# Routed experts in a gated two-layer block: experts' numbers kept in twelve tensor-engine registers, and fewer waits in the tile loop

## The chip, the cores and the metric

The kernel runs on one core of a Trainium2 chip. The metric is the device time of one execution in microseconds. Before the change three executions took 471.23, 474.80 and 475.62 us, a median of 474.8. One more execution was profiled; all rows of the trace are from it.

## The reference

The input is x of 4 batches x 256 tokens x 256 columns, in fp32. Four blocks follow each other, each added to x through a tanh gate: cross attention with a sigmoid gate, a feed-forward block with ternary weights, cross attention with int8-like rounding, and the mixture of experts, in which the change lies:

```
combine = top-4 of softmax(x @ gate_w.T) over E = 16 experts, renormalised
shared  = (silu(g) * u) @ shared_down.T * sigmoid(x @ shared_gate_vec.T)     # 704 hidden columns
for each expert e:  h = silu(x @ gate_e.T) * (x @ up_e.T)                    # 176 hidden columns
                    sparse += (h @ down_e.T) * combine[:, e]
out = x + tanh(g_ffn[1]) * (shared + sparse)
```

The kernel does not run every expert on every token: it sorts the 1024 x 4 token copies by expert.

## The kernel before, in words

The program is written engine by engine; each engine's instructions stand in a fixed order, and semaphores are waited for by hand (`wait_ge(name, count)`). There is no planner around the change.

Routing gives each token copy a place in a DRAM buffer `xs`, so that each block of 128 rows ("tile") belongs to one expert. With padding there are NT = 47 tiles. GpSimd scatters the rows to `xs` with 32 indirect DMAs (line 728). Meanwhile the tensor engine computes the shared expert in NSH = 12 chunks (`gate_or_up`, `shared_down`, lines 1822 to 1838), which the vector engine (`shared_product`, `shared_low`) and the scalar engine help along. Behind the first chunk the vector engine makes the table of the tiles' experts (`tile_compare`, lines 1387 to 1393): a comparison, a sum over 16 columns, and one operation that limits it to 15 and writes 47 integers, `eti`.

Then comes the tile loop. Matrices are split in a high and a low fp16 part, so each product takes three matmuls. For tile i there are, on the tensor engine:

- `gate_up(i, e)`, lines 1890 to 1892: six matmuls of 352 columns into bank i % 2. The weights `we` of all experts lie in SBUF; the place of expert e is worked out in a register ahead of the matmul that reads there (four `FUSED_REGOPS`, shown as ISA in the order below).
- `hidden_columns(i)`, lines 1902 to 1904: three transposes of the hidden rows.
- `tile_down(i, e)`, lines 1919 to 1923: five matmuls of 256 columns, with four `FUSED_REGOPS`.

One turn of the loop issues gate_up(i + 1), the load of expert i + 2 (`value_load`, line 1935: a `TENSOR_LOAD` from SBUF into a register, a range check in `FUSED_REGOPS` and `SEQ_ASSERT`), hidden_columns(i - 1) and tile_down(i - 2). The scalar engine runs per turn `tile_silu` of i + 1 (line 976), `evac_out` of i - 2 (line 991, out of PSUM, scaled by the routing weight) and `tile_high` of i + 1 (line 983). The vector engine runs `evac_hidden` of i - 1 (line 1551, the transposed rows), `tile_product` of i + 1 (line 1524) and `tile_low` of i + 1 (line 1544); after two of its turns `combine` (lines 1531 to 1539) reads routing weights and rows' places that came with the rows. GpSimd scatters each output tile to DRAM `ys` (line 733).

Rows reach SBUF by transposing DMAs of SyncE, one for two tiles (line 570, `transpose_rows`), into a ring of eight tiles; `row_load(i)` names the semaphore and the count of tile i's. The semaphores of the loop: `g_psum` gate_up done, `silu_done`, `h32_done` product done, `hh_done` high part done, `hl_done` low part done, `ht_psum` transposes done, `ht_evac` their copy done, `d_psum` down done, `out_evac` output tile copied.

After the loop SyncE reloads the outputs of each token's four copies, vector engine and GpSimd add them, and the result is stored.

Of the kernel before, what the change touches and what calls it, by code (L numbers as in the profile page):

```python
# [26 lines left out]
F32, BF16, F16, I32 = mybir.dt.float32, mybir.dt.bfloat16, mybir.dt.float16, mybir.dt.int32  # L27
ALU, ACT, AX = mybir.AluOpType, mybir.ActivationFunctionType, mybir.AxisListType
# [9 lines left out]
E, EI, SI = 16, 176, 704  # L38
# [5 lines left out]
NT = (B * S * TOP + E * (P - 1)) // P  # L44
# [8 lines left out]
NSH = 2 * NS  # L53
# [2 lines left out]
HALF = B * S // 2  # L56
VW = 2 * HD + 2
MAGIC = 12582912.0
GROUPS = ((0, T - TPB), (T - TPB, T))
NEG = 1.0e30  # L60
XS, WS, HS = 256.0, 256.0, 16.0
# [32 lines left out]
def flamingo_kernel(nc, x, ctxT, mask_col, mask_row, gates, proj0, proj1, rows, cols, w1, w2, router, experts,  # L94
                    const32, neg_sel, ident16, spread, out):
    es = ExitStack()
    with es:
# [140 lines left out]
        wTl = wT1[:, :, :, :].rearrange("p w k n -> p (w k n)")  # L238
        oh = wTl[:, 0:NT * E].rearrange("p (i e) -> p i e", i=NT)
        etf = wTl[:, 752:752 + NT]  # L240
        eti = wTl[:, 799:799 + NT].bitcast(I32)
        cwt = wTl[:, 940:940 + NT]
        own = wTl[:, 846:846 + NT]
        padded = wTl[:, 893:893 + NT]
# [192 lines left out]
        def row_load(i):  # L437

            return ld_xs[i // 2 % NXP], 16 * (i // 2 // NXP + 1)
# [302 lines left out]
        def _(act):  # L742
# [96 lines left out]
            def route_exp(g):  # L839

                t = slice(*GROUPS[g])
                act.wait_ge(z_done, 2 * g + 2)
# [160 lines left out]
        def _(dve):  # L1003
            v = nc.vector
# [9 lines left out]
            def step(ins):  # L1014

                qc[0] += 1
                ins.then_inc(qsmall, 1)
                dve.wait_ge(qsmall, qc[0])
# [368 lines left out]
            def tile_compare():  # L1387

                done(v.memset(ge[:, :, 0:1], 1.0))
                step(v.tensor_tensor(ge[:, :, 1:GV], c32[:, C_TB:C_END].unsqueeze(2).broadcast_to([P, NT, E]),  # L1390
                                     scan[:, 0, E:2 * E].unsqueeze(1).broadcast_to([P, NT, E]), ALU.is_ge))
                step(v.tensor_reduce(etf, ge[:, :, 1:GV], axis=AX.X, op=ALU.add))
                v.tensor_scalar(eti, etf, float(E - 1), None, ALU.min).then_inc(tab_ready, 1)

            def tile_masks():

# [181 lines left out]
        def _(pe):  # L1578
# [296 lines left out]

            def gate_up(i, e):

                pe.wait_ge(*row_load(i))
                if i >= 2:
                    pe.wait_ge(h32_done, NSH + i - 1)  # L1880
                o = ps[:, i % 2, 0:2 * EI]

                def x(r, k):
                    return xT[:, i // 2 % NXP, r * KC + k, i % 2 * P:(i % 2 + 1) * P]

                def w(low, k):
                    return we[:, bass.ds(e * WE + low * EB + k * 2 * EI, 2 * EI)]

                for k in range(KC):
                    mm(o, x(0, k), w(0, k), start=k == 0, stop=False)  # L1890
                    mm(o, x(1, k), w(0, k), start=False, stop=False)  # L1891
                    ins = mm(o, x(0, k), w(1, k), start=False, stop=k == KC - 1)  # L1892
                ins.then_inc(g_psum, 1)

            def hidden_columns(i):

                pe.wait_ge(hh_done, NSH + i + 1)
                pe.wait_ge(hl_done, NSH + i + 1)
                if i >= 2:
                    pe.wait_ge(ht_evac, i - 1)  # L1900
                dst = bank_f16(4 + i % 2)
                tr(dst[:, 0:P], h16r[:, i % 3, 0:P, 0], idh[:, :])  # L1902
                tr(dst[:, P:2 * P], h16r[:, i % 3, 0:P, 1], idh[:, :])
                tr(dst[:, 2 * P:3 * P], h16[:, i % 3, 2 * P:3 * P], idh[:, :]).then_inc(ht_psum, 1)  # L1904

            def tile_down(i, e):

                pe.wait_ge(ht_evac, i + 1)
                if i >= 2:
                    pe.wait_ge(out_evac, i - 1)  # L1910
                o = ps[:, 6 + i % 2, 0:D]

                def h(j):
                    return hTt[0:HB if j == 2 else P, i % 3, j * P:(j + 1) * P]

                def w(low, r):
                    return we[0:HB if r else P, bass.ds(e * WE + low * EB + KC * 2 * EI + r * D, D)]

                mm(o, h(0), w(0, 0), start=True, stop=False)  # L1919
                mm(o, h(0), w(1, 0), start=False, stop=False)  # L1920
                mm(o, h(1), w(0, 0), start=False, stop=False)
                mm(o, h(2), w(0, 1), start=False, stop=False)
                mm(o, h(2), w(1, 1), start=False, stop=True).then_inc(d_psum, 1)  # L1923

            pe.wait_ge(h32_done, NSH)
            pe.wait_ge(base_done, T)
            pe.wait_ge(we_ready, 16 * (sum(tails) + 1 + NE))
            pe.wait_ge(me_lo, E - NE)
            pe.wait_ge(tab_ready, 1)
            expert = {}  # L1930
            for i in range(-2, NT + 2):
                if 0 <= i + 1 < NT:
                    gate_up(i + 1, expert[i + 1])
                if i + 2 < NT:
                    expert[i + 2] = pe.value_load(eti[0:1, i + 2:i + 3], min_val=0, max_val=E - 1)
                if 0 <= i - 1 < NT:
                    hidden_columns(i - 1)
                if 0 <= i - 2 < NT:
                    tile_down(i - 2, expert[i - 2])


# [50 lines left out]
```

## Time and profile before

| | before |
|---|---|
| three executions | 471.23, 474.80, 475.62 us |
| profiled execution | 471.58 us, its span from first to last instruction 469.8 us |
| array (PE) busy | 332.6 us, 71% of the span |
| weight loads (PEld) | 223.8 us, 48% |
| vector engine (DVE) | 316.7 us, 67% |
| scalar engine (ACT) | 219.4 us, 47% |
| GpSimd (POOL) | 199.0 us, 42% |
| mean granted clock of the tensor engine | 0.861 of full speed |

The shares are averages over unlike stages; the last third of the span is the tile loop. In the rows below PE is a matmul, PEld its weight load, and PEldq or PEq the tensor engine's instruction queue itself: waits, register instructions and the like, which the trace does not count as busy. A matmul's bar is drawn longer than the time after which the next may start, so pitches are read from starts.

### The profile page before, as it was taken

What the parts mean: (1) busy time and instruction counts of PE and PEld (TensorE: products, weight loads), DVE (VectorE), ACT (ScalarE), POOL (GpSimd) and SP (SyncE); (2) the same over time, 40 slices, a digit from 0 to 9 for tenths busy, and PEclk for the clock granted to TensorE, in tenths of its full rate; (3) what the DMA queues carried; (4) which work ended last, traced back from release to release, by engine and by line L of the source; (5) the groups of instructions that cost most, each with busy time, mean ns of one, the idle gap of its engine ahead of it and who ended that gap; (6) DMA issues with size and microseconds to landing.
All of it is one profiled execution on the core that took longest, in us unless ns stands there. A gap on an engine that the chain in (4) does not pass through costs nothing.

```text
span 469.8 us, 7256 instructions
## 1 busy us (share of the span) xinstructions
PE 332.6 (71%) x2080; PEld 223.8 (48%) x2080; DVE 316.7 (67%) x777; ACT 219.4 (47%) x414; POOL 199.0 (42%) x263
## 2 busy tenths in 40 slices
PE   0848997682764553668979586999477999999700
PEld 0635785351554322455859453566244555555400
DVE  2698759978684999898784487766546444444336
ACT  1205456794933675853345333555224555555400
POOL 2632448725543733120401312778503444444533
PEclk9987799985777878886999758999979999999955
DMA  6984480395731011900801100585394567555274
GB/s 206 415 283 114 125 279 11 106 328 188 247 108 53 0 55 54 365 22 1 265 1 39 50 1 14 187 244 185 110 165 116 125 114 144 123 128 103 72 299 167
DMA packets 76709, 65.91 MB, mean 140 GB/s; under 512 B 49952, under 2 KB 68512, under 8 KB 76160
## 3 DMA queue, kind: packets, MB, share of 16 engines
q1 hardware_dynamic: 72880, 54.57, 40.6%
q0 software_dynamic: 3792, 10.88, 6.8%
q8 instruction: 19, 0.31, 0.3%
q14 instruction: 18, 0.15, 0.1%
HBM read 33.66 MB, written 27.18 MB: 130 GB/s over the span
## 4 chain that ended last, share of the span: by engine, by line
PE 37%; DVE 21%; issue 15%; POOL 10%; ACT 9%; DMA 5%; SPq 2%; POOLq 0%; ACTq 0%; DVEq 0%
POOL xs L728 6%; PE ps L1625 3%; PE ps L1890 3%; PE ps L1690 3%; PE ps L1681 2%; PE ps L1891 2%; PE ps L1892 2%; DVE mx L1155 2%; PE ps L1902 2%; PE ps L1919 2%; DMA early<-xs 2%; PE ps L1773 2%; PE ps L1664 1%; PE ps L1775 1%; ACT mid L800 1%
## 5 line engine op out<-in xcount | busy, mean ns | idle before, releaser
L733 POOL DMA_INDIRECT ys<-qhl,mid x47 | 46.2, 984 | 64.1 <-ACT qhl L991 63.0
L728 POOL DMA_INDIRECT xs<-early,mid x32 | 36.3, 1135 | 25.7 <-issue 25.7
L1544 DVE TENSOR_TENSOR late<-hT,late 128x176 f16<-128x176 f32 x47 | 16.8, 358 | 37.0 <-ACT late L983 37.0
L991 ACT ACTIVATE qhl<-ps,wT 128x256 f32<-128x256 f32 x47 | 22.2, 473 | 34.4 <-PE ps L1923 32.8
L616 POOL TENSOR_SCALAR ve<-mv 128x2 f32<-128x2 f32 x16 | 5.0, 312 | 76.9 <-DVE mv L1027 76.6
L1890 PE MATMUL ps<-early 128*128 x94 | 30.6, 326 | 6.9 <-DMA early<-xs 6.9
L1891 PE MATMUL ps<-early 128*128 x94 | 30.3, 322 | 0.0
L1892 PE MATMUL ps<-early 128*128 x94 | 30.1, 320 | 0.0
L1155 DVE TENSOR_REDUCE mx<-ps 128x8 bf16<-128x512 f32 x32 | 20.5, 684 | 6.3 <-PE ps L1641 6.0
L1664 PE MATMUL ps<-qhl,early 128*128 128x256 f16 x64 | 20.0, 312 | 6.3 <-ACT PT L790 3.3
L1551 DVE COPY late<-ps 128x384 f16<-128x384 f16 x47 | 16.7, 356 | 11.2 <-PE ps L1904 10.7
L976 ACT ACTIVATE hT<-ps 128x176 f32<-128x176 f32 x47 | 14.8, 316 | 19.6 <-PE ps L1892 19.6
L983 ACT ACTIVATE late<-hT 128x176 f16<-128x176 f32 x47 | 18.4, 391 | 6.1 <-DVE hT L1524 6.0
L1524 DVE SCALAR_TENSOR_TENSOR hT<-ps,hT 128x176 f32<-128x176 f32 x47 | 15.5, 331 | 7.3 <-ACT hT L976 7.2
L1665 PE MATMUL ps<-qhl,early 128*128 128x256 f16 x64 | 19.9, 311 | 0.0
L1666 PE MATMUL ps<-qhl,early 128*128 128x256 f16 x64 | 19.7, 307 | 0.0
L1667 PE MATMUL ps<-mT,negs 128*128 128x256 bf16 x64 | 19.5, 305 | 0.0
L1822 PE MATMUL ps<-xhl,late 128*128 128x512 f16 x48 | 19.2, 400 | 0.4 <-ACT xhl L749 0.4
L1823 PE MATMUL ps<-xhl,late 128*128 128x512 f16 x48 | 18.8, 391 | 0.0
L1824 PE MATMUL ps<-xhl,late 128*128 128x512 f16 x48 | 18.7, 390 | 0.0
L1681 PE MATMUL ps<-early,PT 128*128 128x34 f32 x128 | 17.7, 305 | 0.7 <-DVE early L1220 0.4
L1681 PEld LDWEIGHTS ps<-early,PT 128*128 128x128 f32 x128 | 17.4, 221 | 1.6 <-issue 0.8
(291 smaller groups left out, 1070.6 us busy)
## 6 DMA issues: line engine op xcount, KB each, us to landing
early<-wx SPq DMA_DIRECT2D x10, 608.0 KB, 5.7
xs<-xhl SPq DMA_DIRECT2D x5, 1152.0 KB, 5.7
early<-ys SPq DMA_DIRECT2D x8, 512.0 KB, 6.5
wx<-late SPq DMA_DIRECT2D x5, 608.0 KB, 3.3
wx<-xhl SPq DMA_DIRECT2D x5, 608.0 KB, 3.3
late<-experts SPq DMA_DIRECT2D x6, 384.0 KB, 4.5
early<-w SPq DMA_DIRECT2D x2, 1024.0 KB, 11.0
early<-rows SPq DMA_DIRECT2D x1, 1664.0 KB, 15.3
```

The lines of the kernel that those rows point to most:

```text
L728: gp.indirect_dma_start(xs, bass.IndirectOffsetOnAxis(idx[:, t, k:k + 1], 0), XRi[:, t, :], None, bounds_check=XROWS - 1).then_inc(scat_do ...
L733: gp.indirect_dma_start(ys, bass.IndirectOffsetOnAxis(tok[:, i:i + 1], 0), oev[:, i % NOUT, :], None, bounds_check=TOP * B * S + NT * P - ...
L991: nc.scalar.activation(oev[:, i % 4, :], ps[:, 6 + i % 2, 0:D], ACT.Copy, scale=cwt[:, i:i + 1]).then_inc(out_evac, 1)
L1155: v.tensor_reduce(mx[:, u, :].rearrange("p (i c k) -> p c i k", i=4, k=2)[:, c], ps[:, c, :].rearrange("p (i k m) -> p i k m", i=4, k=2), ...
L1664: mm(o, high, qh[:, b % 2, c, :], start=True, stop=False)
L1665: mm(o, high, ql[:, b % 2, c, :], start=False, stop=False)
L1666: mm(o, low, qh[:, b % 2, c, :], start=False, stop=False)
L1667: ins = mm(o, negs[:, i, c, :], mT[:, b % 2, :], start=False, stop=True)
L1681: ins = mm(ps[:, bank, VW * j:VW * (j + 1)], PT[:, b % 2, i, c, u * P:(u + 1) * P], V[layer][:, b, j, :], start=True, stop=True)
L1890: mm(o, x(0, k), w(0, k), start=k == 0, stop=False)
L1891: mm(o, x(1, k), w(0, k), start=False, stop=False)
L1892: ins = mm(o, x(0, k), w(1, k), start=False, stop=k == KC - 1)
```

## The change

The vector engine makes, behind the table of 47 numbers, twelve integers of four numbers each (base 16): `quads`, by three small operations. The table's tail is padded to 48 columns. The tensor engine loads the twelve integers into registers ahead of the loop and takes the number of tile i by a shift of 4 (i % 4) and an AND with 15; one AND alone where i % 4 is 0.

Waits: `gate_up` waits for `hl_done` of tile i - 2 where it waited for `h32_done` of the same tile, and for its rows in even tiles alone, as two tiles come with one DMA. `hidden_columns` waits for nothing but in the last two tiles, and `tile_down` for `out_evac` in the last alone. `h32_done` and `tab_ready` are now waited for ahead of the twelve loads, `base_done`, `we_ready` and `me_lo` behind them.

```diff
+NQ = -(-NT // 4)
...
-        eti = wTl[:, 799:799 + NT].bitcast(I32)
+        four = wTl[:, 752:752 + 4 * NQ].rearrange("p (q j) -> p q j", j=4)
+        quad = wTl[:, 800:800 + NQ]
+        quads = wTl[:, 812:812 + NQ].bitcast(I32)
...
+                step(v.memset(wTl[:, 752 + NT:752 + 4 * NQ], 0.0))
                 step(v.tensor_reduce(etf, ge[:, :, 1:GV], axis=AX.X, op=ALU.add))
-                v.tensor_scalar(eti, etf, float(E - 1), None, ALU.min).then_inc(tab_ready, 1)
+                step(v.tensor_scalar(etf, etf, float(E - 1), None, ALU.min))
+                step(v.scalar_tensor_tensor(quad, four[:, :, 3], float(E), four[:, :, 2], ALU.mult, ALU.add))
+                step(v.scalar_tensor_tensor(quad, quad, float(E), four[:, :, 1], ALU.mult, ALU.add))
+                v.scalar_tensor_tensor(quads, quad, float(E), four[:, :, 0], ALU.mult, ALU.add).then_inc(tab_ready, 1)
...
             def gate_up(i, e):
-                pe.wait_ge(*row_load(i))
                 if i >= 2:
-                    pe.wait_ge(h32_done, NSH + i - 1)
+                    pe.wait_ge(hl_done, NSH + i - 1)
+                if i % 2 == 0:
+                    pe.wait_ge(*row_load(i))
...
             def hidden_columns(i):
-                pe.wait_ge(hh_done, NSH + i + 1)
-                pe.wait_ge(hl_done, NSH + i + 1)
-                if i >= 2:
-                    pe.wait_ge(ht_evac, i - 1)
+                if i + 2 >= NT:
+                    pe.wait_ge(hl_done, NSH + i + 1)
...
             def tile_down(i, e):
                 pe.wait_ge(ht_evac, i + 1)
-                if i >= 2:
+                if i == NT - 1:
                     pe.wait_ge(out_evac, i - 1)
...
             pe.wait_ge(h32_done, NSH)
+            pe.wait_ge(tab_ready, 1)
+            four_experts = [pe.value_load(quads[0:1, q:q + 1], min_val=0, max_val=E ** 4 - 1) for q in range(NQ)]
+            def expert(i):
+                return (four_experts[i // 4] >> (4 * (i % 4))) & (E - 1)
             pe.wait_ge(base_done, T)
             pe.wait_ge(we_ready, 16 * (sum(tails) + 1 + NE))
             pe.wait_ge(me_lo, E - NE)
-            pe.wait_ge(tab_ready, 1)
-            expert = {}
             for i in range(-2, NT + 2):
                 if 0 <= i + 1 < NT:
-                    gate_up(i + 1, expert[i + 1])
-                if i + 2 < NT:
-                    expert[i + 2] = pe.value_load(eti[0:1, i + 2:i + 3], min_val=0, max_val=E - 1)
+                    gate_up(i + 1, expert(i + 1))
...
                 if 0 <= i - 2 < NT:
-                    tile_down(i - 2, expert[i - 2])
+                    tile_down(i - 2, expert(i - 2))
```

What this does to the tensor engine's order is seen at three places. `we` lies in the buffer `early`, the hidden rows in `late`, the table in `wT`; lines of the changed kernel are 6 to 8 higher. First, from the end of gate_up to the start of tile_down in the middle of the loop, before:

```order
L1892 MATMUL ps<-early 128x352
L1935 TENSOR_LOAD wT
L1935 ISA x2
L1902 MATMUL ps<-idh,late 128x128 [waits ht_evac,hl_done,hh_done]
L1903 MATMUL ps<-idh,late 128x128
L1904 MATMUL ps<-idh,late 128x128
L1919 ISA [waits out_evac,ht_evac]
```

and now:

```order
L1900 MATMUL ps<-early 128x352
L1908 MATMUL ps<-idh,late 128x128
L1909 MATMUL ps<-idh,late 128x128
L1910 MATMUL ps<-idh,late 128x128
L1925 ISA [waits ht_evac]
```

The load, its two check instructions and four of five waits have gone. Second, from tile_down to the next gate_up, before:

```order
L1923 ISA
L1923 MATMUL ps<-early,late 128x256
L1890 ISA [waits h32_done,ld_xs1]
L1890 MATMUL ps<-early 128x352
L1891 MATMUL ps<-early 128x352
```

and now, in a tile with a row wait:

```order
L1929 ISA
L1929 MATMUL ps<-early,late 128x256
L1898 REGISTER_ALU [waits ld_xs3,hl_done]
L1898 REGISTER_ALU
L1898 ISA
L1898 MATMUL ps<-early 128x352
L1899 MATMUL ps<-early 128x352
```

Two register operations have come in behind the wait, and the wait is for another semaphore. Third, where the shared expert ends and the loop begins, before:

```order
L1838 MATMUL ps<-late,qhl 128x256
L1935 TENSOR_LOAD wT [waits me_lo,we_ready,tab_ready,base_done,h32_done]
L1935 ISA x2
L1890 ISA [waits ld_xs0]
L1890 MATMUL ps<-early 128x352
```

and now (of the twelve loads the first and the last):

```order
L1845 MATMUL ps<-late,qhl 128x256
L1933 TENSOR_LOAD wT [waits tab_ready,h32_done]
L1933 ISA x2
...
L1933 TENSOR_LOAD wT
L1933 ISA x2
L1898 REGISTER_ALU [waits me_lo,ld_xs0,we_ready,base_done]
L1898 ISA
L1898 MATMUL ps<-early 128x352
```

Twelve loads stand where one stood, and four of the waits have moved behind them.

## Rows read from the trace of the kernel before

**Rows 1.** Windows: length, busy us per engine, granted clock, DMA share, GB/s

```profile
362.00:441.00 79.00, 74.32 (x545) 42.26 (x543) 37.35 (x117) 41.13 (x116) 37.48 (x39) 1.00 0.55 116
```

**Rows 2.** By line, 362 to 441: count, ns min/median/max, first and last start

```profile
L1935 PEldq TENSOR_LOAD <-wT x37: 296/301/315, 363.1 to 437.4; - x37
L1935 PEldq FUSED_REGOPS  x37: 151/151/151, 363.5 to 437.8; - x37
L1935 PEldq SEQ_ASSERT  x37: 18/18/18, 363.7 to 438.0; - x37
...
L1900 PEldq EVENT_SEMAPHORE  x39: 51/51/153, 363.7 to 440.3; - x39
...
L1890 PEldq FUSED_REGOPS  x76: 46/46/46, 362.5 to 439.3; - x76
```

**Rows 3.** Timeline of one tile: start, us, engine, line, form, idle before and releaser

```profile
396.39 0.31 PE L1892 MATMUL ps<-early 128*128 x1
...
396.74 0.32 ACT L976 ACTIVATE hT<-ps 128x176 f32<-128x176 f32 x1 [0.17 <-PE ps L1892]
...
396.81 0.22 PE L1902 MATMUL ps<-idh,late 128*128 128x128 f16 x1
...
397.18 0.36 DVE L1551 COPY late<-ps 128x384 f16<-128x384 f16 x1 [0.22 <-PE ps L1904]
...
397.45 0.33 DVE L1524 SCALAR_TENSOR_TENSOR hT<-ps,hT 128x176 f32<-128x176 f32 x1
...
397.56 0.28 PE L1923 MATMUL ps<-early,late 96*128 x1
...
397.88 0.47 ACT L991 ACTIVATE qhl<-ps,wT 128x256 f32<-128x256 f32 x1 [0.83 <-PE ps L1923]
...
398.25 0.39 ACT L983 ACTIVATE late<-hT 128x176 f16<-128x176 f32 x1
...
398.68 0.36 DVE L1544 TENSOR_TENSOR late<-hT,late 128x176 f16<-128x176 f32 x1 [0.90 <-ACT late L983]
```

**Rows 4.** Timeline, PE: two pieces early in the loop, array without a gap

```profile
346.16 0.22 PE L1902 MATMUL ps<-idh,late 128*128 128x128 f16 x1
...
346.32 0.31 PE L1890 MATMUL ps<-early 128*128 x1
...
347.07 0.31 PE L1892 MATMUL ps<-early 128*128 x1
...
351.71 0.27 PE L1919 MATMUL ps<-early,late 128*128 x1
...
352.15 0.27 PE L1923 MATMUL ps<-early,late 96*128 x1
```

**Rows 5.** Start of the loop: a wait by line, two gate_ups' first matmuls (tiles 0, 4)

```profile
L1929 PEldq EVENT_SEMAPHORE  x1: 2900/2900/2900, 334.4 to 334.4; - x1
...
341.50 0.47 PE L1890 MATMUL ps<-early 128*128 x1 [5.96 <-DMA early<-xs]
...
350.35 0.32 PE L1890 MATMUL ps<-early 128*128 x1 [0.96 <-DMA early<-xs]
```

**Rows 6.** Timeline, DVE and PE, around the second `combine`

```profile
355.43 0.36 DVE L1544 TENSOR_TENSOR late<-hT,late 128x176 f16<-128x176 f32 x1 [0.85 <-ACT late L983]
355.69 0.80 DVE L1531 TENSOR_TENSOR PT<-PT,wT 128x624 f32<-128x624 f32 x1
...
359.35 0.35 DVE L1551 COPY late<-ps 128x384 f16<-128x384 f16 x1
...
359.84 0.28 PE L1919 MATMUL ps<-early,late 128*128 x1 [1.86 <-DVE late L1551]
```

**Rows 7.** Page, costliest groups: count, busy us, mean ns, idle before, releaser

```profile
L733 POOL DMA_INDIRECT ys<-qhl,mid x47 | 46.2, 984 | 64.1 <-ACT qhl L991 63.0
```

**Rows 8.** Timeline, DVE and PE: second chunk of the shared expert

```profile
293.68 0.69 DVE L1493 TENSOR_TENSOR qhl<-oo,qhl 128x512 f16<-128x512 f32 x1 [0.69 <-ACT qhl L955]
...
296.49 0.27 PE L1836 MATMUL ps<-late,qhl 128*128 128x256 f16 x1
```

## Prediction

> **What bounds the kernel now.** I read the views in this order: the page's shares, one window over the tile loop, the tensor engine's own queue by line, one tile in the timeline, and then the two ends of the loop. The page and the window over the loop [rows 1] say that the loop over the 47 expert tiles is a quiet, periodic stretch: from 362 to 441 us the array shows 74.3 of 79 us busy at a granted clock of 1.00 (2.4 GHz), the vector engine 37.4, the scalar engine 41.1, GpSimd 37.5, the DMA engines 55%. That reads like a full array, but it is not one. A matmul's bar is longer than the time it keeps the next one out: in a piece where the array had a full queue, six gate/up matmuls start 0.15 us apart, the three transposes take 0.16 us together, and five down matmuls start 0.11 us apart [rows 4]. One tile of array work is therefore 6 x 0.15 + 0.16 + 5 x 0.11 = **1.61 us**. The loop needs more: the load of the expert's number on line 1935 runs once per tile, 37 of them from 363.1 to 437.4 us [rows 2], so 74.3 / 36 = **2.064 us** a tile. 0.45 us of every tile is not array work.
>
> Where it goes is seen in one tile [rows 3]: the last gate/up matmul starts at 396.39, so its stream ends at 396.54, and the first transpose starts at 396.81, 0.27 us later. The trace blames a scalar-engine instruction (line 983). It cannot be that: the transposes of this turn belong to a tile two back, whose `tile_high` ran two periods earlier. What stands between the two matmuls in the queue is the register load, its range arithmetic, an assertion and a wait. Their bars are 301 + 151 + 18 + 51 ns [rows 2]. With eight address computations of 46 ns and three waits of 51 ns (those of lines 1880 and 1910 are like that of line 1900) the queue's fourteen non-matmul instructions have 991 ns of bars in 2064 ns; the remaining 1073 ns are 77 ns for each, the hand-over between instructions and the passing on of matmuls. So the engine's **instruction queue** paces the loop: it is never ahead of the array, and a bar of any length in it is time.
>
> **The change, part by part.**
>
> *Load, arithmetic and assertion out of the loop.* They cost the queue 470 + 3 x 77 = 701 ns a tile. *Three waits out:* lines 1900 and 1910 have gone, the gate/up's row wait stands in every second tile: 2.5 x 128 = 320 ns. Back in come a shift and an AND (only the AND in every fourth tile). Nothing in the trace is a lone register operation. The bounds are the shortest and the longest bar that only touches registers, 18 and 151 ns [rows 2]; nothing below zero, since it is an instruction more. I take 46 ns, the address computation's, as it is also a few integer operations on a register: with 77 ns it makes 123 ns, 246 for two. The queue then needs 8 x 123 + 246 + 64 = 1.29 us a tile. That is less than the array's 1.61, so the queue runs ahead and stops being the bound.
>
> *What is late next.* The wait ahead of gate/up asks for more than before: for `hl_done` of the tile two back, not for `h32_done`. That closes a loop over two tiles, through the vector and the scalar engine. From the rows of one tile [rows 3], with E the end of the gate/up stream, and the transposes now starting at E: the copy starts 0.37 after the first transpose (396.81 to 397.18), so E + 0.37; the product 0.27 later, E + 0.64 (SiLU, from E + 0.20 for 0.32, is done). The last down matmul starts at E + 0.16 + 0.44 = E + 0.60; `evac_out` 0.32 after it (397.56 to 397.88), E + 0.92; `tile_high` 0.37 later, E + 1.29; `tile_low` 0.43 later, E + 1.72, and it ends 0.36 later, E + 2.08. From a vector result to the first matmul behind one address computation it took 0.14 us (the copy ends at 359.70, the matmul starts at 359.84 [rows 6]); the two register operations add 0.25. The next but one gate/up starts at E + 2.47 and takes 0.90, so two periods are 3.37 us and one is 1.685. Every fourth tile has one operation less, which takes off 0.015: **P = 1.67 us**. With 18 ns bars it is 1.64, with 151 ns 1.76, and the array's 1.61 is the floor. So the new wait costs about 0.06 us a tile over the floor.
>
> Beside it at that pace: the vector engine is free of `tile_low` 0.26 after its start (355.43 to 355.69, the step behind it [rows 6]), at E + 1.98, and the next copy is due at E + 2.04; the scalar engine ends `tile_high` at E + 1.68 and the next SiLU is due at E + 1.87; GpSimd, at 984 ns an output scatter, has 64 us idle over the loop [rows 7], 1.36 a tile of which 0.4 goes. All fit, none with much room.
>
> *The gain:* 38 tiles from the ninth on at 2.064 - 1.67 = 0.394 us: **15.0 us**.
>
> *The start of the loop.* Twelve loads now stand in a row: 12 x 0.70 = 8.4 us. The queue is through with the shared expert at 334.4 (there the wait of line 1929 begins [rows 5]), so they end at about 342.9 and the first gate/up comes near 343.2, not 341.50: 1.7 us late. The fourth gate/up starts at 346.32 [rows 4] and lasts 0.90; shifted it ends at 348.9. The fifth waits for its rows by DMA until 350.35 [rows 5], whatever the tensor engine does. So it costs nothing, with 1.4 us to spare; without that cover it would be 1.7. Rule and row part here: the row has a `TENSOR_LOAD` at 301 ns. The Trainium skill (DMA: Bandwidth & Descriptors, Latency and other measured facts) puts the floor of a tensor_load at about 600 ns; by that the twelve would take 3.6 us more, 2.2 of them past the cover, and the sum would be that much smaller. The trace disagrees, 37 times out of 37.
>
> *The meta step.* `combine` holds the vector engine from 355.69 to 359.35 [rows 6]. At the new pace its predecessor starts at 350.35 + 1.67 + 0.90 + 1.72 = 354.64 and the copy behind it near 358.6, 0.8 us earlier than now. But the gate/up behind it now waits also for a `tile_high` and a `tile_low` (0.39 + 0.36). Between 0 and 0.8 us of gain; I take **0.3**, near the lower end because of that wait.
>
> *The vector engine's table* grows by one element's memset and three small operations of 12 columns, each below the 0.33 us of the 176-column one in rows 3: at most 1.3 us. What waits behind them is the shared expert's second chunk: its `shared_low` ends at 294.37 and the array takes it up at 296.49 [rows 8], 2.1 us later. Nothing. The row scatters of GpSimd are released ahead of this table.
>
> *After the last tile* everything is as before: scatters, reloads, sums.
>
> Sum: 15.0 + 0.3 = 15.3 us. The profiled execution took 471.6 us (its span of 469.8, in the table of times, and 1.8 around it), so 456.3 in its own terms. The median of the three runs shown is 474.8, 3.2 above it; I add half of that: **458 us**.
>
> **The rivals.**
>
> *A. The helper loop is longer than its sum* (14%). The loop through product, `evac_out`, `tile_high` and `tile_low` has 0.06 us of room on the vector engine and 0.19 on the scalar one; if a copy slips behind a `tile_low`, or a register operation is nearer to 151 ns than to 46, all of it adds. With 0.4 us more per two tiles P is 1.87, the gain 38 x 0.194 + 0.3 = 7.7 and the time 465.5. For it: the strengthened wait is real. Against: each distance is read with the engines in the same order.
>
> *B. The rows don't come fast enough* (7%). The transposing loads feed two tiles each; the DMA engines' share of 0.55 becomes 0.68 at 1.67 us a tile. If a pair can't land faster than 3.8 us, P is 1.90, the gain 6.5, the time 466.7. Against: the loads are issued seven tiles ahead, and after 351 the trace has no wait for them.
>
> *C. The queue was not the bound, or the edit doesn't reach it* (4%). If the 0.27 us in front of the transposes were the semaphore of line 983, nothing would go: 472 to 475. Against it is the order of tiles above, and the sum of bars and hand-overs that comes out at the period.
>
> *D. Slower* (3%). One mechanism: the shift and the AND are expensive in this queue, like a load. They lie inside the two-tile loop, behind `hl_done`, where nothing hides them. The loop loses from the point where they exceed 2 x 2.064 - 0.90 - 0.14 - 2.08 = 1.01 us together, 0.5 each. A load with its hand-over is 0.38. At 0.6 each P is 2.155, 38 x 0.09 = 3.5 us lost, with the other 0.3: about 478. Only the missing row for such an operation keeps this alive.
>
> **How the numbers follow.** The forecast (P between 1.61 and 1.76: 454 to 462) has 72%. A and B, still faster, 21%; C 4%, D 3%. The range takes the forecast's own bounds, 1.61 giving 38 x 0.454 + 0.8 = 18 us, 453.6 in the profiled execution's terms, and reaches to A: 452.5 to 465.5; B's end, C and D are outside. A difference of 1% (4.7 us) is what a measurement of this kernel can tell from none; every case but C and D exceeds it, save a B worse than priced: faster 0.93, same 0.04, slower 0.03.
>
> **What would show it.** In the changed profile: no `TENSOR_LOAD` after 343; transposes that start 0.15 us after the last gate/up matmul instead of 0.42; tiles 1.6 to 1.75 us apart; the idle time of the array, if any, in front of the gate/up, put down to the vector engine's `tile_low`; first gate/up near 343, fifth still at 350.3; the two register operations at about 46 ns each. Wrong it is if the array idles in front of the transposes still, if gate/up waits for DMA past 352, if the register operations have bars of 0.3 us or more, or if the fifth gate/up moves past 351.

## The result, and the profile after

| | before | after |
|---|---|---|
| median (lowest to highest) | 473.01 us (470.52 to 475.62, 4 runs) | 459.92 us (455.81 to 461.23, 4 runs) |
| profiled execution, its span | 471.58, 469.8 us | 460.60, 458.8 us |
| mean granted clock | 0.861 | 0.836 |

The ratio is 0.973 with a 95% interval of 0.967 to 0.978: **faster by 2.7%**. Forecast were 458.0 us within 452.5 to 465.5.

The window over the loop, of after (columns as in [rows 1]):

```profile
366.00:428.00 62.00, 61.93 (x524) 44.03 (x522) 34.41 (x113) 40.06 (x112) 36.02 (x38) 1.00 0.62 146
```

Where 79 us had 74.3 us of busy array, 62 us now have 61.9: the array's bars have no gap left. The DMA share went from 0.55 to 0.62.

By line, the tensor engine's queue over the start and over the loop (count, ns min/median/max, first and last start), as in [rows 2]; then the first transpose of each tile between 366 and 424 us:

```profile
L1933 PEldq TENSOR_LOAD <-wT x12: 294/302/742, 337.7 to 345.5; - x12
L1933 PEldq FUSED_REGOPS  x12: 146/146/165, 338.5 to 345.8; - x12
...
L1898 PEldq FUSED_REGOPS  x76: 46/46/46, 366.0 to 428.0; - x76
L1898 PEldq ALU_OP  x65: 32/36/36, 367.7 to 427.6; - x65
...
L1908 PE MATMUL ps<-idh,late x35: 219/219/219, 367.2 to 423.8; 128*128 128x128 f16 x35
```

No load stands after 345.5 (343 was forecast; the loads began 3.3 us later than forecast, for the reason that the first row of the table below gives). The twelve loads fill 337.7 to 346.1, the 8.4 us that the prediction gave them. The new register operations are the `ALU_OP` rows, 32 to 36 ns each. The last row is the pitch: (423.8 - 367.2) / 34 = **1.665 us** a tile, where it was 2.064.

One tile of after, in the timeline, to be laid beside [rows 3]:

```profile
397.06 0.31 PE L1900 MATMUL ps<-early 128*128 x1
397.21 0.22 PE L1908 MATMUL ps<-idh,late 128*128 128x128 f16 x1
...
397.58 0.36 DVE L1558 COPY late<-ps 128x384 f16<-128x384 f16 x1
...
397.85 0.33 DVE L1531 SCALAR_TENSOR_TENSOR hT<-ps,hT 128x176 f32<-128x176 f32 x1
...
398.12 0.47 ACT L994 ACTIVATE qhl<-ps,wT 128x256 f32<-128x256 f32 x1 [0.40 <-PE ps L1929]
398.50 0.39 ACT L986 ACTIVATE late<-hT 128x176 f16<-128x176 f32 x1
398.92 0.36 DVE L1551 TENSOR_TENSOR late<-hT,late 128x176 f16<-128x176 f32 x1 [0.74 <-ACT late L986]
...
399.61 0.32 PE L1898 MATMUL ps<-early 128*128 x1
```

The transpose starts 0.15 us after the last gate/up matmul (0.42 before). With E = 397.21, the copy is at E + 0.37, the product at E + 0.64, `evac_out` at E + 0.91, `tile_high` at E + 1.29 and `tile_low` at E + 1.71. It ends at 399.28, and 0.33 us later the gate/up starts that waited for it, at E + 2.40. With its 0.90 that is 3.30 us for two tiles; in the trace the pitches alternate between 1.69 and 1.62, together 3.31.

**Where the 11.0 us between the two spans come from**, cut at the first row scatter, the first transposing load, and the first gate/up matmul of tiles 4, 8 and 46:

| stretch | before | after | difference |
|---|---|---|---|
| start to the first row scatter | 290.8 | 294.2 | +3.4 |
| to the first transposing load | 47.25 | 48.62 | +1.4 |
| to tile 4 | 12.32 | 12.04 | -0.3 |
| tile 4 to 8 (the second `combine` in it) | 10.23 | 9.81 | -0.4 |
| tile 8 to 46 | 78.47 | 63.15 | **-15.3** |
| tile 46 to the end | 30.72 | 30.92 | +0.2 |

Some executions fall in a slower state of the chip: the ratios leave them out, the medians count them in, and the trace of one experiment below, the one with both of two edits, fell in it and is left out. The loop gave what it was to give, and two rows of the table are against it. The first has the same instructions in both kernels, and the second is the change's own work.

### The profile page after: what moved, and what is told of

The parts are those of the page before. It is cut to its first block, busy times and chain, and to the rows that moved or that the text cites. A ratio compares the mean times of both kernels' runs of the same rounds, so it can differ in the third digit from the quotient of the medians.

```text
span 458.8 us, 7125 instructions
## 1 busy us (share of the span) xinstructions
PE 326.7 (71%) x2080; PEld 231.1 (50%) x2080; DVE 315.0 (69%) x781; ACT 219.6 (48%) x414; POOL 200.7 (44%) x263
## 4 chain that ended last, share of the span: by engine, by line
PE 38%; DVE 22%; issue 14%; POOL 11%; ACT 9%; DMA 4%; SPq 1%; POOLq 0%; ACTq 0%; DVEq 0%
POOL xs L731 7%; PE ps L1898 3%; PE ps L1632 3%; PE ps L1900 3%; PE ps L1899 3%; PE ps L1697 3%; PE ps L1688 3%; DVE mx L1158 2%; PE ps L1780 2%; PE ps L1782 2%; DMA early<-proj 2%; PE ps L1671 1%; ACT mid L803 1%; PE ps L1673 1%; PE ps L1672 1%
## 5 line engine op out<-in xcount | busy, mean ns | idle before, releaser
L731 POOL DMA_INDIRECT xs<-early,mid x32 | 37.6, 1175 | 25.9 <-issue 25.9
L1671 PE MATMUL ps<-qhl,early 128*128 128x256 f16 x64 | 19.4, 302 | 6.0 <-ACT PT L793 3.1
L1673 PE MATMUL ps<-qhl,early 128*128 128x256 f16 x64 | 19.2, 300 | 0.0
L1672 PE MATMUL ps<-qhl,early 128*128 128x256 f16 x64 | 19.2, 300 | 0.0
L1780 PE MATMUL ps<-early,hT 128*128 128x256 f32 x32 | 11.9, 510 | 10.2 <-issue 7.2
L1632 PE MATMUL ps<-hT,wT 128*128 128x256 f32 x32 | 14.9, 646 | 5.7 <-ACT hT L752 5.2
L1898 PEld LDWEIGHTS ps<-early 128*128 128x128 f16 x94 | 9.3, 99 | 18.2 <-issue 13.9
```

What stands on the lines that cost most here:

```text
L731: gp.indirect_dma_start(xs, bass.IndirectOffsetOnAxis(idx[:, t, k:k + 1], 0), XRi[:, t, :], None, bounds_check=XROWS - 1).then_inc(scat_do ...
L1632: ins = mm(ps[:, bank, c * S:(c + 1) * S], w[:, k, c * P:(c + 1) * P], hT[:, k, b * S:(b + 1) * S], start=k == 0, stop=k == KC - 1)
L1671: mm(o, high, qh[:, b % 2, c, :], start=True, stop=False)
L1672: mm(o, high, ql[:, b % 2, c, :], start=False, stop=False)
L1673: mm(o, low, qh[:, b % 2, c, :], start=False, stop=False)
L1780: mm(ps[:, bank, 0:D], hT[:, k, t * P:(t + 1) * P], p0[:, W_G, k, :], start=k == 0, stop=k == KC - 1)
```

## The experiments

The theory was: the tensor engine's instruction queue paced the loop, the load was the larger part of it, and a loop over two tiles through `hl_done` paces it now. The rival was that the waits alone had been the cost; and for the time that the table above shows as lost, that the four small vector operations or the twelve loads cost what the prediction left out. Every kernel was compared with the kernel before on the same chip, whose median was 474.7 to 474.9 us. With a margin of 2% against it, all kernels that were run several times are faster, except three where it stays unclear: the waits alone, the product's wait in its first four runs, and the late small operations. "Pitch" is worked out from the first and the last start of one transpose line between 366 and 424 us.

### The same two kernels again

> The changed kernel once more. Theory (queue freed; two-tile loop through hl_done): the tiles are 1.66 us apart again, two of them 3.31 us (1.62 and 1.69 in turn), and from the fifth to the ninth gate/up 9.8 us. The 4.8 us by which the stages ahead of the loop were longer in the first profile of the changed kernel (transposing loads first issued at 342.9 against 338.0 us) are the run's own: clock phases and scatters of another length; then this profile has another figure, and the ratio to before stays near 0.97. Rival: the longer table on the vector engine or the moved waits cost them, then the first transposing load is again issued 4 to 5 us later than in a run of the kernel before.

> The kernel before once more, for a second trace. Theory: tiles 2.06 us apart, as in the first; the first transposing load is issued anywhere between 338 and 343 us, since the lead-in's length is the run's own. Rival (the change lengthens the lead-in): 338 us again.

After took 460.71 us (454.90 to 464.34, 6 runs), ratio 0.964 (0.957 to 0.970). Before took 475.44 (one run). From the first row scatter to the end of the span, before took 179.0 and 179.1 us in its two traces, after 164.5 and 165.4. The time up to the first scatter moved in both kernels: 290.8 and 294.5 in before, 294.2 and 293.6 in after, and 289.6 in the third trace of after below. So the +3.4 us of the table is no effect of the change. One place of it, in two windows each (columns as in [rows 1]); after does in the windows from 242 us what before does in those from 240 us. Of before:

```profile
240.00:242.00 2.00, 1.20 (x10) 0.85 (x11) 1.96 (x7) 0.38 (x1) 0.00 (x0) 1.00 0.00 0
242.00:244.00 2.00, 2.00 (x21) 1.84 (x19) 1.97 (x8) 1.39 (x5) 0.00 (x0) 1.00 0.00 0
```

and of after:

```profile
242.00:244.00 2.00, 1.20 (x10) 0.94 (x10) 1.96 (x8) 0.38 (x1) 0.00 (x0) 0.84 0.00 0
244.00:246.00 2.00, 2.00 (x11) 1.69 (x10) 1.61 (x6) 1.10 (x4) 0.00 (x0) 0.50 0.00 0
```

Both kernels have the same partly idle window first. Behind it the granted clock was 0.50 (1.2 GHz) in after and 1.00 in before, and 11 matmuls fit where 21 did. Such a phase is there in one execution and not in the next. By the starts of the same scalar-engine instructions after was 1.6 us behind before at 237 us and 3.3 us behind at 244, so this place is about half of the 3.4 us; the rest came in smaller pieces before it.

### The registers alone

Into after come all the old waits.

```diff
             def gate_up(i, e):
+                pe.wait_ge(*row_load(i))
                 if i >= 2:
-                    pe.wait_ge(hl_done, NSH + i - 1)
-                if i % 2 == 0:
-                    pe.wait_ge(*row_load(i))
+                    pe.wait_ge(h32_done, NSH + i - 1)
...
             def hidden_columns(i):
-                if i + 2 >= NT:
-                    pe.wait_ge(hl_done, NSH + i + 1)
+                pe.wait_ge(hh_done, NSH + i + 1)
+                pe.wait_ge(hl_done, NSH + i + 1)
+                if i >= 2:
+                    pe.wait_ge(ht_evac, i - 1)
...
-                if i == NT - 1:
+                if i >= 2:
                     pe.wait_ge(out_evac, i - 1)
```

> The twelve registers of the change, with all waits of the kernel before in the tile loop. Theory (the tensor engine's instruction queue was the bound, and the new hl_done wait is now): the queue needs 8 x 123 for the address computations, 2 x 96 for shift and AND, and three waits of about 128, together 1.56 us, less than the array's 1.61; gate/up waits for the product again, so the two-tile loop is open: tiles 1.61 to 1.64 us apart, a bit less than the 1.66 of the changed kernel, and the time 1 to 2 us below its. Rival 1 (the waits taken out carry a good part of the gain): 1.75 to 1.95 us a tile, 4 to 11 us slower than the changed kernel. Rival 2 (transposes wait for tile_high): 2.0 us.

457.64 us (455.82 to 460.99), ratio 0.967 (0.961 to 0.973). Its transposes, by line:

```profile
L1909 PE MATMUL ps<-idh,late x36: 219/219/219, 366.7 to 423.1; 128*128 128x128 f16 x36
```

The pitch is (423.1 - 366.7) / 35 = 1.611 us, which is the array's own 1.61 from [rows 4]. Once the load has gone, the old waits cost nothing, and the pitch is even 0.05 below that of after: the wait for `h32_done` is met sooner than the one for `hl_done`.

### The waits alone

Into before come the new waits of the tile loop; the load per tile and its table stay as they were.

```diff
             def gate_up(i, e):
-                pe.wait_ge(*row_load(i))
                 if i >= 2:
-                    pe.wait_ge(h32_done, NSH + i - 1)
+                    pe.wait_ge(hl_done, NSH + i - 1)
+                if i % 2 == 0:
+                    pe.wait_ge(*row_load(i))
...
             def hidden_columns(i):
-                pe.wait_ge(hh_done, NSH + i + 1)
-                pe.wait_ge(hl_done, NSH + i + 1)
-                if i >= 2:
-                    pe.wait_ge(ht_evac, i - 1)
+                if i + 2 >= NT:
+                    pe.wait_ge(hl_done, NSH + i + 1)
...
-                if i >= 2:
+                if i == NT - 1:
                     pe.wait_ge(out_evac, i - 1)
```

(This diff is against before.)

> The kernel before, one load per tile, with the waits of the changed kernel. Theory: the queue needs 8 x 123 + 701 for the load and its check + 64 for half a wait, 1.75 us a tile, which is more than the array's 1.61 and stays the bound: tiles 1.75 us apart (gain 38 x 0.31 = 12 us over before). If the load must be awaited behind the matmuls issued ahead of it, up to 1.85. Rival 1 (the load itself is the cost, the waits none): 2.06 us a tile, no gain. Rival 2 (a transposing wait on the scalar engine was the bound): 1.66 as in the changed kernel, all of the gain.

462.24 us (461.63 to 464.16), ratio 0.976 (0.971 to 0.981). By line, its loads, its transposes' second line, and its row scatters:

```profile
L1934 PEldq TENSOR_LOAD <-wT x47: 296/300/480, 338.0 to 427.5; - x47
...
L1902 PE MATMUL ps<-idh,late x33: 219/219/219, 366.0 to 423.0; 128*128 128x128 f16 x33
...
L728 POOL DMA_INDIRECT xs<-early,mid x32: 972/977/1538, 291.4 to 336.2; - x32
```

The pitch is (423.0 - 366.0) / 32 = 1.78 us. The waits alone bring 0.28 of the 0.40 us, the registers alone 0.45; they don't add, since below 1.61 the array is the bound. Taking the prediction's 1.29 us of queue, and the 701 ns of the load without the 246 of the two register operations, one gets 1.75 us, 0.03 below the measured pitch. The rival, that the waits were all of it, falls with the 1.61 us of the registers alone.

### The product's wait instead of the low part's

```diff
-                    pe.wait_ge(hl_done, NSH + i - 1)
+                    pe.wait_ge(h32_done, NSH + i - 1)
...
-                if i + 2 >= NT:
-                    pe.wait_ge(hl_done, NSH + i + 1)
+                pe.wait_ge(hl_done, NSH + i + 1)
```

> The changed kernel, but gate/up waits for the product (h32_done) again, and the transposes wait on themselves for hl_done. Theory (the two-tile loop through hl_done sets 3.31 us for two tiles): it opens, and the array's own 1.61 us is left in odd and even tiles alike; mean 1.61 to 1.64, 1 to 2 us off the loop. The fifth gate/up comes about 0.3 us earlier behind the first transposing load, as in the kernel with registers alone (11.8). Rival (the 1.62 and 1.69 in turn come from the row wait in every second tile, or from the shift): 1.66 stays.

455.21 us (451.74 to 456.20), ratio 0.959 (0.952 to 0.965).

```profile
L1907 PE MATMUL ps<-idh,late x36: 219/219/220, 366.4 to 422.8; 128*128 128x128 f16 x36
```

The pitch is 1.611 us again, and the alternation of after is gone. That is the two-tile loop shown by opening it: a wait less strong ahead of gate/up, in exchange for one wait a tile in front of the transposes, where the queue has time.

> The changed kernel with the product's wait, once more, on the same chip as the other two. Theory: tiles 1.61 us apart, 2 us below the changed kernel by the tiles; from run to run the lead-in and a fall of the tensor engine's clock behind the meta step move the total by up to 4 us. Rival: the 455.2 us were luck, and it is level with the changed kernel.

The same kernel again took 459.00 us (456.65 to 463.04, 6 runs), ratio 0.968 (0.962 to 0.975). Its ten runs have a median of 456.7, the fourteen runs of after that enter the ratios one of 458.1. In its two traces tiles 8 to 46 take 61.3 and 62.2 us, in the three of after 63.1 to 63.5; the totals of this one kernel spread over 11 us and do not tell that.

### Six register operations for two

Four more ANDs, without effect on the value, stand in every number of an expert.

```diff
-                return (four_experts[i // 4] >> (4 * (i % 4))) & (E - 1)
+                return (((((four_experts[i // 4] >> (4 * (i % 4))) & 4095) & 1023) & 255) & 63) & (E - 1)
```

> The changed kernel with four more AND operations (six register operations for a tile in place of two; five in every fourth) behind the wait for hl_done; the number that comes out is the same. Theory (each lies in the two-tile loop with 96 ns, a bar of 36 and 60 of hand-over): two tiles take 3.31 + 0.38 = 3.69 us, 1.85 a tile, 7 us slower than the changed kernel. Rival (the loop is bound by the array or by the queue's throughput, not by the chain through hl_done): the queue's sum is 1.27 + 0.38 = 1.65, so tiles stay at 1.66. Rival 2 (the queue alone, with a longer hand-over): below 1.75.

463.92 us (one run). By line between 366 and 430 us, and the transposes to 424:

```profile
L1898 PEldq ALU_OP  x201: 32/32/36, 366.0 to 429.3; - x101
...
L1908 PE MATMUL ps<-idh,late x31: 219/219/220, 367.6 to 423.0; 128*128 128x128 f16 x31
```

The pitch is (423.0 - 367.6) / 30 = 1.85 us; the median sum of two pitches is 3.68, 0.37 more than in after, for four operations. So one costs some 93 ns: its bar of 32 to 36 and a hand-over of 60. The queue's own sum, 1.65 us by the expectation, lies below the 1.85 us measured, so it is not the queue as a whole that is late: the operations lie behind the wait for `hl_done`, in the loop over two tiles, where nothing hides them.

### The small vector operations at another place

The memset and the three packing operations move from behind the first chunk of the shared expert to its eleventh of twelve.

```diff
-                step(v.memset(wTl[:, 752 + NT:752 + 4 * NQ], 0.0))
...
+            def tile_quads():
+                step(v.memset(wTl[:, 752 + NT:752 + 4 * NQ], 0.0))
...
+                if n == NSH - 2:
+                    tile_quads()
```

> The changed kernel, with the four new small operations of the table moved from the shared expert's first chunk to its last but one. Theory (a scatter of GpSimd can't begin while a long vector operation runs, so the scatters' 32 bars depend on how the two streams fall against each other; the four operations shift the vector stream by 0.5 us and cost one slot): from the first scatter to the first transposing load 47.25 us, as in the three traces without them, not 48.6; 1.3 us less in all, tiles 1.66 us as before. Rival 1 (the 48.6 are chance or come from the waits on the tensor engine): 48.6 stays. Rival 2 (any vector operation more costs its length, wherever): between 47.8 and 48.6.

460.83 us (459.43 to 462.16), ratio 0.974 (0.968 to 0.979). The row scatters on the page of before, of after and of this kernel (count, busy us, mean ns, idle before):

```profile
L728 POOL DMA_INDIRECT xs<-early,mid x32 | 36.3, 1135 | 25.7 <-issue 25.7
```

```profile
L731 POOL DMA_INDIRECT xs<-early,mid x32 | 37.6, 1175 | 25.9 <-issue 25.9
```

```profile
L731 POOL DMA_INDIRECT xs<-early,mid x32 | 36.4, 1138 | 25.7 <-issue 25.7
```

The scatters took 1.3 us more in after and don't here; from the first of them to the first transposing load it was 47.25 us in both traces of before, 48.53 to 48.62 in three traces of after, and 47.49 here. So the small operations do cost 1.3 us, at the place where the change put them. But the total does not fall by that. The start of the loop by line and in the timeline:

```profile
L1938 PEldq TENSOR_LOAD <-wT x12: 295/302/510, 335.1 to 342.7; - x12
...
343.80 0.47 PE L1903 MATMUL ps<-early 128*128 x1 [7.54 <-issue]
...
L573 SPq DMA_TRANSPOSE early<-xs x24: 1197/1234/4709, 338.4 to 416.1; - x24
...
352.12 0.32 PE L1903 MATMUL ps<-early 128*128 x1 [0.40 <-DVE late L1556]
```

The rows now come earlier, and the first gate/up starts 5.42 us after the first transposing load, not 3.5: it waits for the loads. Tile 4 (the last row) starts 13.74 us after it (12.32 in before), and the wait ahead of it is for `tile_low` (line 1556 here), not for rows. Against after that is 1.1 us less in the scatters and 1.7 us more behind them. Nor does the total show the rest: the clock fell behind the second `combine` in this trace, as the last section tells.

### Both of these

> Both edits: gate/up waits for the product, the four operations late. Theory: they add up, 1.62 us a tile and 47.25 us of scatters: 2.5 to 3.5 us below the changed kernel, 17 us below the kernel before, ratio 0.962 to 0.966. Rival (one of the two gains is chance, or the array can't go below 1.66): at most 1.5 us.

457.80 us (453.75 to 461.97, 6 runs), ratio 0.965 (0.959 to 0.970): nothing beyond the single edits that can be measured, and no sign of the 2.5 to 3.5 us below after that were expected.

### The loads spread over the shared expert

The product's wait, the small operations behind the seventh chunk, and the twelve loads three by three in the last four chunks.

```diff
+                if n == 6:
+                    tile_quads()
...
+                if n >= 8:
+                    if n == 8:
+                        pe.wait_ge(tab_ready, 1)
+                    four_experts += [pe.value_load(quads[0:1, q:q + 1], min_val=0, max_val=E ** 4 - 1)
+                                     for q in range(3 * (n - 8), 3 * (n - 8) + 3)]
```

> The kernel with the product's wait, the four small operations of the table behind the shared expert's seventh chunk, where the rhythm of scatters and vector operations repeats, and the twelve loads three by three behind its last four chunks, where the instruction queue runs 2 us ahead of the array. Theory: scatters to first transposing load 47.3 to 47.6 us in place of 48.6; the first gate/up 3.4 to 3.5 us behind that load's issue, as without loads (3.7 with twelve loads in a row, 5.4 where the rows came early); tiles 1.61 us apart. Together 1.5 us below the kernel with the product's wait alone, on the same lead-in. Rival 1 (loads hold up the shared expert's matmuls): the last chunk ends later by up to 2 us and with it the first gate/up. Rival 2 (four operations in the seventh chunk cost a slot there too): 48.5 us of scatters.

458.06 us (454.87 to 459.28, 6 runs), ratio 0.965 (0.960 to 0.971). Row scatters and loads by line:

```profile
L731 POOL DMA_INDIRECT xs<-early,mid x32: 969/975/1547, 293.4 to 338.2; - x32
...
L1890 PEldq TENSOR_LOAD <-wT x12: 296/301/543, 321.2 to 334.2; - x12
```

From the first scatter to the first transposing load it took 47.25 us, to the first gate/up 3.56 more (before: 47.25 and 3.47): both costs are gone. From the first scatter to the end it is 162.4 us, 2.1 to 3.0 below the three traces of after. But the two traces of the product's wait alone had 162.2 and 163.0, so the 1.5 us expected beyond it are not shown; one gate/up in this trace came 3.12 us behind its forerunner, not 1.61, and that difference is as large. No difference of the totals between this kernel, the one with the product's wait and after can be measured.

### After, a third time

> The changed kernel on the same chip as the other two: 1.66 us a tile, scatters 48.6 us, a ratio to before of 0.965 to 0.973.

457.13 us (456.42 to 462.17, 6 runs), ratio 0.967 (0.961 to 0.973), beside the two kernels above on the same chip.

## Why the prediction held, and where it did not

*The queue as the bound: shown.* The transposes moved up by the 0.27 us that the trace had put down to a scalar-engine instruction. The two halves of the change have their own pitches, 1.61 and 1.78 us, where the prediction's terms give 1.61 and 1.75. The load itself was priced a little high: in the tile of [rows 3] its three instructions and the wait behind them start at 396.06, 396.42, 396.63 and 396.70, which is 0.64 us for the load, not 0.70.

*P = 1.67: measured 1.665, with one term mis-sized.* Each distance of the loop up to the end of `tile_low` came out within 0.01 us. The register operation was taken as 123 ns (46 + 77). It measured 36 + 60, 96 ns, which puts the next gate/up at E + 2.40 for E + 2.47 and the period at 1.655 for 1.67. That 1.665 is the mean has another part: three pitches of 1.75 to 1.84 behind tiles 26, 34 and 42, whose cause stays open. So the agreement to 0.005 us is in part luck: two small errors cancel.

*The `combine` step*: 0.4 us for the 0.3 taken, by the table; the second trace of before has 10.02 us there, not 10.23, and by it the gain is 0.2.

*The vector engine's table, the step that failed.* "Nothing", it said, as the shared expert's second chunk had 2.1 us of room, and since the scatters are released ahead of the table. What they are released by was the wrong question. They run beside the vector engine all through the shared expert, and their length hangs on what it does when they start. In before, GpSimd in the timeline:

```profile
292.63 0.97 POOL L728 DMA_INDIRECT xs<-early,mid  x1 [0.30 <-issue]
...
325.66 1.31 POOL L728 DMA_INDIRECT xs<-early,mid  x1 [0.30 <-issue]
327.27 1.54 POOL L728 DMA_INDIRECT xs<-early,mid  x1 [0.30 <-issue]
```

and the vector engine at the same time:

```profile
292.30 0.68 DVE L1485 SCALAR_TENSOR_TENSOR oo<-ps,oo 128x512 f32<-128x512 f32 x1
...
325.43 0.69 DVE L1493 TENSOR_TENSOR qhl<-oo,qhl 128x512 f16<-128x512 f32 x1 [0.69 <-ACT qhl L955]
326.54 1.43 DVE L1307 SCALAR_TENSOR_TENSOR early<-mid,early 128x1216 f16<-128x1216 f32 x1 [0.41 <-ACT early L830]
```

At 325.66 a vector operation was running that ended at 326.12; the scatter ended 0.85 us later, at 326.97. At 327.27 one was running that ended at 327.97; the scatter ended 0.84 us later. But the one that was running at 292.63, until 292.98, lengthened nothing, as long as the one at 325.43 though it was: one of its inputs (`ps`) is in PSUM, while the other two read both from SBUF. Of the 31 scatters behind the first in before, 13 are longer than 0.98 us, and each ends 0.84 to 0.85 us after such an operation with two SBUF inputs that ran at its start. The four small operations delay the vector engine's next steps by 0.77 us against the scatters, so that others meet; the sum is 37.6 us for 36.3. The vector engine is back in step 18 us after the first scatter, the scatters are not. The longest of after began just behind the start of an operation of 1.42 us with two SBUF inputs:

```profile
314.51 2.17 POOL L731 DMA_INDIRECT xs<-early,mid  x1 [0.30 <-issue]
```

One case of after does not fit: such an operation had begun 0.02 us before the scatter at 306.79, which took 0.97 us all the same. That the place decides and not the operations is shown by the two kernels that have them elsewhere (47.49 and 47.25 us to the first transposing load). The Trainium skill (GPSIMD Engine Reference, Specifications) says that GpSimd shares its SBUF interfaces with the vector engine and that they contend when a vector instruction has two SBUF inputs or a 2-port mode; the trace agrees for two inputs, with the numbers above.

*The start of the loop.* The loads took the 8.4 us. Two gate/ups of after, the first matmuls of tiles 0 and 4, beside [rows 5]:

```profile
346.59 0.47 PE L1898 MATMUL ps<-early 128*128 x1 [7.58 <-DMA early<-xs]
...
354.91 0.32 PE L1898 MATMUL ps<-early 128*128 x1 [0.42 <-DVE late L1551]
```

From the first transposing load it is 3.73 us to the first and 12.04 to the second, 3.47 and 12.32 in before. So tile 4 was not late, and the first tile by 0.3 us, not the 1.7 foreseen. (By the clock of the trace tile 4 starts at 354.91, past the 351 that the prediction named as a sign of being wrong; 3.4 us of that lie ahead of the first scatter and 1.4 in the scatters.) But "it costs nothing, with 1.4 us to spare" held in part for a reason that the prediction did not have: the rows were themselves 1.3 us late, from the scatters. Where they came on time, in the kernel with the late small operations, tile 4 came 1.4 us later than in before. And the cover itself was misjudged: the prediction shifted the first four gate/ups as they stood in before, 4.82 us from the first to the fourth, and let the fifth wait for rows alone. Under the new wait it is 5.87 us to the fourth in after, and the wait ahead of tile 4 is put down to `tile_low`, no longer to its rows; tile 4 follows tile 0 by 8.32 us in after as in the kernel with the late small operations, so whatever delays tile 0 delays it too. The Trainium skill (DMA: Bandwidth & Descriptors, Latency and other measured facts) has a tensor_load at no less than about 600 ns; the twelve here have a median of 302 ns (the longest took 742), the 47 in the kernel with the waits alone one of 300, so the runs disagree.

*The level.* Half of the 3.2 us between the profiled run and the median was added: 458.0. Medians of after were 459.9, 460.7 and 457.1. For the 15.3 us of the sum the table has 15.3 + 0.4 + 0.3, less 1.4 for the scatters and 0.2 at the end, 14.4 us from the first scatter on; in the mean of the traces it is 14.0 us (165.0 in three of after for 179.1 in two of before). That the median landed within 2 us of the forecast is also the run's: the stretch ahead of the first scatter spread by more than that.

*The rivals.* A's room was there: no distance of the loop grew. B: of the eight transposing loads up to 366 us one made gate/up wait, the first; none later did, at a DMA share of 0.62. C fell with the transposes. D asked for 0.5 us per register operation, and it is 0.1.

## What to carry to other kernels

In a loop of short matmuls, add up the bars in the tensor engine's queue and some 60 to 77 ns for each hand-over before believing a busy array: at 14 non-matmul instructions in 2.06 us the queue was the bound, and a register loaded ahead of the loop with a shift and an AND replaced 0.64 us by 0.2. A wait that is left out because another implies it should not be paid for with a stronger one on the path: here it closed a loop over two tiles, and the weaker wait gave 1.61 us for 1.665. And "nothing waits for this" has to be asked of the engine beside it too: 0.8 us of small vector work made GpSimd's scatters 1.3 us longer at one place, and not at two others.

## What the runs showed of the hardware

- A register operation of the tensor engine's queue: bar 32 to 36 ns, with hand-over about 93 to 96 ns. An address computation 46 ns, a load of one integer from SBUF 294 to 302 ns, its range arithmetic 146 to 151.
- An indirect scatter of GpSimd takes 0.97 us, and up to 1.54 (before) and 2.17 (after) where a vector operation with two SBUF inputs runs at its start; in before each of the thirteen then ends 0.84 to 0.85 us after that operation.
- The array idles in the second `combine`: 1.9 and 1.7 us at a stretch in before, 2.0 to 2.6 in all others. In six of the seven traces of the experiments' kernels, not in the five of before and after, the clock falls behind it; the kernel with the product's wait has it in one trace and not in the other. Windows of the kernel with the late small operations (columns as in [rows 1]):

```profile
358.00:360.00 2.00, 0.28 (x4) 0.10 (x2) 1.93 (x5) 0.00 (x0) 1.23 (x2) 1.00 0.47 110
360.00:362.00 2.00, 0.74 (x5) 0.40 (x5) 1.50 (x7) 1.02 (x3) 0.00 (x0) 1.00 0.65 161
362.00:364.00 2.00, 1.98 (x12) 1.39 (x13) 0.85 (x4) 0.73 (x3) 1.06 (x1) 0.67 0.00 0
364.00:366.00 2.00, 2.00 (x10) 1.07 (x9) 0.66 (x3) 0.76 (x2) 0.00 (x0) 0.50 0.19 66
```

and of after:

```profile
360.00:362.00 2.00, 1.06 (x9) 0.63 (x7) 1.93 (x4) 0.47 (x1) 1.70 (x2) 1.00 0.65 178
362.00:364.00 2.00, 0.45 (x4) 0.39 (x5) 1.59 (x6) 0.31 (x2) 0.32 (x1) 1.00 0.86 203
364.00:366.00 2.00, 1.57 (x14) 0.98 (x13) 1.24 (x5) 1.30 (x5) 0.42 (x1) 1.00 0.00 0
```

Both are idle for about the same time; in the first the clock then stands at 0.50 (1.2 GHz) and two tiles take 2.50 and 2.39 us, some 1.6 us more than two others, and in the second it stays at 1.00. What decides between them stays open; it is as large as what the last edits could bring. Larger still is what lies ahead of the first scatter, where no edit reaches: 288.0 to 295.7 us in the twelve traces. Together they are enough to keep the totals of the last kernels from parting.
